# A dense graph-convolution stage whose hardware loop runs 28 supersteps per pass, twice, in place of 4 supersteps, fourteen times

## The diff under test

The loop's body is written out over 28 supersteps (seven rounds of four) in place of four, and the loop makes two passes in place of fourteen. The first four supersteps, the last two and the drain stay as they are, and so does what each superstep does.

```diff
@@ -1562,6 +1562,8 @@
     NT, NQ, NC = S.NT, S.SUPER, CHUNKS
     SLOTS = 4
     BODY = 4
+    LOOPS = 2
+    ROUNDS = (NQ // BODY - 1) // LOOPS
     DUO = 2
@@ -1610,10 +1612,11 @@
             for q in range(BODY):
                 slot(q, 0, q)
-            with eng.Fori(1, NQ // BODY) as i:
-                for a in range(BODY):
-                    slot(i * BODY + a, i, BODY + a)
-            for q in range(NQ // BODY * BODY, NQ + tail):
+            with eng.Fori(0, LOOPS) as i:
+                for t in range(ROUNDS):
+                    for a in range(BODY):
+                        slot(i * (ROUNDS * BODY) + ((t + 1) * BODY + a), i * ROUNDS + (t + 1), BODY + a)
+            for q in range((1 + LOOPS * ROUNDS) * BODY, NQ + tail):
                 slot(q, q // BODY, q)
```

## The computation

```python
ew = _inv_sqrt(out_deg)[row] * w * _inv_sqrt(in_deg)[col]
mf = (x @ W_f.T)[row] * ew[:, None]
y_forward = jax.ops.segment_sum(mf, col, num_segments=n_nodes)
mb = (x @ W_b.T)[col] * ew[:, None]
y_backward = jax.ops.segment_sum(mb, row, num_segments=n_nodes)
y = jnp.concatenate([y_forward, y_backward], axis=-1) + bias_param
```

## Baseline

| | |
|---|---|
| median of three runs | 5715.37 us |
| the profiled execution, its own time | 5716.83 us |
| its span | 5715.0 us |
| mean granted TensorE clock | 0.847 |
| busy: TensorE matmul / VectorE / ScalarE / GpSimd | 4226.1 / 3441.8 / 1657.6 / 2237.6 us |
| the changed stage, from its first `build` to its last `merge` | 3532.38 to 4926.75 us of the span |
| instructions | 87173 |

### Profiler output for the unedited kernel

The page is one execution under the profiler, slowest core; times in us unless marked ns, Lnnn a source line. Parts: engine busy times, 40 slices in busy tenths (PEclk is TensorE's granted clock), DMA queues, the critical chain, the costliest instruction groups (busy, mean ns, idle before and its releaser), DMA issues. The chain is left out here.

```text
span 5715.0 us, 87173 instructions
## 1 busy us (share of the span) xinstructions
PE 4226.1 (74%) x27330; PEld 3044.6 (53%) x27331; DVE 3441.8 (60%) x7230; ACT 1657.6 (29%) x2860; POOL 2237.6 (39%) x2208
## 2 busy tenths in 40 slices
PE   1664777777777777774699932898989898869993
PEld 0442555555555555553588831555555555557882
DVE  5954666666666666669511168887878787760115
ACT  0122333333333333322122253333333333231111
POOL 1716777777777777750144413000000000112220
PEclk9996777777777777775799975999999999959996
DMA  4457666666666666652266523454444444413332
GB/s 103 86 201 190 170 167 167 167 166 167 169 169 169 167 167 167 167 126 77 83 204 212 190 95 96 80 83 73 80 75 77 76 76 76 101 53 132 114 112 97
DMA packets 962997, 735.11 MB, mean 129 GB/s; under 512 B 719230, under 2 KB 848182, under 8 KB 960727
## 3 DMA queue, kind: packets, MB, share of 16 engines
q1 hardware_dynamic: 858631, 441.86, 30.6%
q0 software_dynamic: 104144, 289.95, 18.9%
HBM read 484.24 MB, written 93.26 MB: 101 GB/s over the span
## 5 line engine op out<-in xcount | busy, mean ns | idle before, releaser
L1102 POOL DMA_INDIRECT gat_rows<-h_rows,gat_sources x1664 | 1578.1, 948 | 509.1 <-issue 484.9
L1340 PE MATMUL gat_sum_ps<-gat_rows,gat_onehot 128*128 128x265 f32 x3328 | 1168.7, 510 | 3.0 <-DVE gat_rows L1232 2.3
L1340 PEld LDWEIGHTS gat_sum_ps<-gat_rows,gat_onehot 128*128 128x128 f32 x3328 | 792.0, 250 | 190.4 <-issue 4.9
L1734 ACT CAST gnn_z<-build_ps 128x392 bf16<-128x392 f32 x992 | 475.8, 487 | 961.4 <-PE build_ps L1749 957.1
L1676 DVE TENSOR_TENSOR onehot_low<-dense_codes,dense_iota_bf 128x2048 bf16<-128x2048 bf16 x496 | 604.6, 1219 | 0.4
L1655 POOL DMA_INDIRECT front_rows<-zf_piece_rows,vrow_nodes x62 | 64.2, 1035 | 1345.2 <-PE front_ps L1781 1335.1
L1781 PE MATMUL front_ps<-x_res_wide,front_rows 128*128 128x448 bf16 x2604 | 575.0, 358 | 0.0
L1759 PE MATMUL back_ps<-zb_pieces,gnn_z 128*128 128x384 bf16 x3038 | 572.3, 329 | 0.0
L1749 PE MATMUL build_ps<-onehot_high,onehot_low 128*128 128x49 bf16 x7936 | 367.6, 188 | 261.5 <-DVE onehot_high L1676 143.9
L1749 PEld LDWEIGHTS build_ps<-onehot_high,onehot_low 128*128 128x128 bf16 x7936 | 342.6, 98 | 406.2 <-issue 248.2
L1232 DVE TENSOR_TENSOR gat_rows<-gat_rows,gat_numerators_ps 128x1024 f32<-128x1024 f32 x416 | 502.1, 1207 | 0.0
(11 more groups left out here) (361 smaller groups left out, 5459.5 us busy)
## 6 DMA issues: line engine op xcount, KB each, us to landing
moe_w<-in_L_ffn_W SPq DMA_DIRECT2D x112, 512.0 KB
gat_targets<-gat_step_targets SPq DMA_DIRECT2D x104, 512.0 KB
moe_w<-in_L_ffn_w SPq DMA_DIRECT2D x32, 1024.0 KB
gat_rows<-h_rows,gat_sources POOLq DMA_INDIRECT x1664
moe_taken<-moe_rows_out SPq DMA_DIRECT2D x21, 896.0 KB, 11.1
moe_rows_out<-gat_slot_zeros SPq DMA_DIRECT2D x36, 512.0 KB
gat_flags<-gat_tile_flags SPq DMA_DIRECT2D x104, 128.0 KB
normal_rows<-moe_xn_all SPq DMA_DIRECT2D x14, 896.0 KB, 4.0
```

The costliest lines, as they stand in the source:

```text
L1102: pool.indirect_dma_start(out=g[:, b, t, :], out_offset=None, in_=T.h[:, :], in_offset=bass.IndirectOffsetOnAxis(ap=idx[:, b, t:t + 1], ax ...
L1340: last = pe.matmul(po[:, s % BANKS, 0:W], o[:, b, s * SUB + t, :], g[:, b, s * SUB + t, :], start=t == 0, stop=t == SUB - 1)
L1734: nc.scalar.copy(AT[:, k % 2, :, CHUNK * c:CHUNK * (c + 1)], pb[:, c % 2, 0:CHUNK * NT].rearrange("p (u h) -> p h u", u=CHUNK)).then_inc(a ...
```

## Timing with the edit

Change in run time: -1.9%.

The changed kernel takes 5603.28 us (median of 8 runs, 5601.81 to 5607.08), the kernel before, run beside it, 5714.92 us (5710.28 to 5717.11, 8 runs). The ratio is 0.9807 with a 95% interval of 0.9796 to 0.9818: 111.6 us less. The profiled execution's span is 5601.6 us, mean granted TensorE clock 0.853.

The account below looks back on a forecast made before the run. TensorE was taken to set the pace of the changed stage; twelve of its 13 loop returns go, 12 x 9.09 = 109 us, so 5715.4 - 109 = 5606 us, with a range from 5594 to 5632 us.

Parts of the forecast that it names:

- The price of a return: TensorE's loop in the changed stage: each return costs 9.09 us, 94.17 us per four supersteps against 85.08 without one.
- a stretch of three supersteps: Superstep 4 to 7, without a return: 63.81 us, 21.27 each, so four supersteps take 85.08 us.
- The way to the other side: Long body outruns instruction supply, TensorE stalls every four supersteps, far return costs double: 5724 us; slower by over 0.2%: 0.04.
- the reason: TensorE's idle time at each loop return, 8.09 us in two waits, read as fetching the loop's first instructions again.

## Review

### Why the prediction was right

**The cause: twelve returns of TensorE's loop are gone, at 9.25 us each.** Before, TensorE stood still at each of the loop's 13 returns, first for about 2.4 us and then for about 5.3 us, waiting for nothing that the profile shows (100.7 us in 26 waits); after, at one return (8.6 us in two waits). Four supersteps, one pass of the old loop, took 94.17 us with a return and take 84.92 without one. 12 x 9.25 = 111 us, and 111.6 us were measured, with an interval of 104 to 117 us. With the long body on TensorE alone, and VectorE and ScalarE returning 13 times as before, the kernel took 0.9808 of the time before; the whole change gives 0.9807. With the short body on TensorE alone it took 0.9996.

**The size.** Forecast were 109 us and 5606 us; it became 5603.28 us. The price of a return was put at 9.09 us, with the pace without a return taken from a stretch of three supersteps, which happened to leave out the shortest of the four (21.10 us); with it the price is 9.25. Both sums meet the measured gain within 3 us, which is closer than its interval allows one to claim.

**A price per return, whatever the body's length.** The prediction multiplied one price by the number of returns. With seven passes (six returns) the kernel gained 65.0 us, with one pass (none) 118.3 us: 9.3 and 9.1 us for each return removed, the same within their intervals. The return that is left jumps back over 28 supersteps in place of 4 and costs 9.66 us, little more.

**The way to the other side did not occur.** It was feared that a long written-out body would outrun the supply of instructions. With all 56 supersteps written out TensorE has no wait of this kind at all.

**What the reason lacked.** The prediction read the price as the engine fetching the loop's first instructions again. The packets on the instruction queues bear that out. Queue q8 carried 181 of them, of 16 KB each, in the kernel before and 151 after (packets, MB, share of the 16 DMA engines):

```profile
q8 instruction: 181, 2.97, 0.2%
```

```profile
q8 instruction: 151, 2.47, 0.2%
```

It is 151 with the long body on TensorE alone and 181 with the short body on TensorE alone, so that this queue follows TensorE's loop. Each of the 26 waits of before ends 1.3 to 1.9 us after such a packet has landed, the first wait of a return behind one packet and the second behind the next. The second is no wait for a semaphore: it lies before the last of eight matmuls that the kernel issues one after another without a wait between them. The Trainium skill, in Runtime: NRT & Kernel Launch, section Instruction fetch mechanics, says that a taken branch to a target outside the instructions held forces a DMA fetch before the engine goes on, and that straight runs are fetched ahead; these traces agree, with waits only behind the jump and none in 56 supersteps without one.

But 9.25 us is not a fixed price of the fetch. It depends on where the loop returns, and by the runs it is made up as follows:

| part | us | measured as |
|---|---|---|
| one wait behind the jump | 1.8 | return moved to three quarters of a superstep: 1.79 us |
| a longer first and a second wait at the superstep's end | 3.0 | return at the end, its transpose left out: 4.81 - 1.79 |
| the DMA transpose issued just then | 2.9 | with it 7.75, without it 4.81; within the superstep 4.89 against 1.79 |
| what is left: matmuls at a lower clock, less short waits that fall away | 1.5 | 9.25 - 7.75 |

The transpose adds about 3 us of wait at either place, so that part is shown. In the price of a return it makes 2.8 us at the superstep's end (9.25 against 6.45; by the kernel's time 2.5 us, 5710.87 us with these 13 transposes and 5678.82 without them) and 4.9 us within the superstep (7.09 against 2.16), where the longer wait brought the lower clock with it.

The last part is a remainder. Behind the return at 3971.42 us of the kernel before the clock was granted at 0.50 for 4 us. TensorE's busy time in the stage fell by 28.0 us with the change, 2.3 us for each return that went. Against that, its short waits for VectorE and ScalarE rose from 50.1 us (the last two lines below) to 60.7 us, 0.9 us for each return: there are 47 of either kind before and 58 and 59 after, so the long waits had taken the place of about one of each.

```profile
3971.50:3975.50 4.00, 4.00 (x20) 2.36 (x21) 0.80 (x2) 0.53 (x2) 0.00 (x0) 0.50 0.46 106
```

```profile
PE merge_ps L1768 <- DVE back_rows L1695: 33.1, 47, 1.3
PE build_ps L1749 <- ACT gnn_z L1734: 17.0, 47, 0.4
```

Why TensorE waits for the second packet at the superstep's end is only argued. With the return at three quarters of a superstep a second packet follows too, 3.3 us after the first as at the end without the transpose, and TensorE does not wait for it. One reading is the length of the instructions: at the end 15 matmuls of 49 columns stand behind the jump and are through in 0.6 us, while the other two places have seven matmuls of 384 columns among the first fifteen, which give the next fetch more time. Another is how many instructions behind the jump the first packet still brings, since the runs with the return at the superstep's end all begin the loop at the same place of TensorE's program. No run changed either alone.

### What to carry to other kernels

Where the engine that sets the pace shows pairs of "issue" waits once per pass of a hardware loop, take the price of a return from the pace of the stage (the period with a return, less the same work without one) and multiply it by the returns; a longer body removes them, and the returns of the engines that had slack cost nothing here. Where the body can't grow, move the return: away from a burst on the DMA engines, and, though that part is only argued, ahead of long instructions. Moving TensorE's return to three quarters of a superstep, with the body as short as before, brought the kernel to 0.9839 of its time, and writing out all supersteps to 0.9790.

### What was not expected of the hardware

A DMA transpose in flight lengthened TensorE's wait behind a jump by about 3 us, although the two share no data and no semaphore: 1.79 to 4.89 us within the superstep, 4.81 to 7.75 us at its end. The start of each packet in the traces shows why: the second instruction packet of a return at the superstep's end takes no longer itself (0.93 us with the transpose, 1.11 without it), but it starts later. It starts 6.3 us after the first with the transpose and 3.3 us after it without. In the kernel before, at the return that TensorE leaves at 3971.42 us, the transpose's packets fill the 16 DMA engines from 3964.50 to 3968.95 us and no instruction packet starts; the next 1.05 us have it (packets that start in the window, MB, and their whole time as a share of the window, which can pass 100%):

```profile
q1 hardware_dynamic: 3695, 0.95, 114.9%
```

```profile
q1 hardware_dynamic: 264, 0.07, 206.5%
q8 instruction: 1, 0.02, 5.6%
```

So the fetch stands in line behind the transpose's packets. With the return one eighth into a superstep it is the same: the packet starts 2.3 us after TensorE's wait has begun, where with the return at three quarters it started 1.0 us ahead of it.

The clock made part of the price: with the return one eighth into a superstep, around the end of an idle time of 4.87 us it was granted at 0.57 (the 4 us from 3683 on), and with the return at three quarters, after one of 1.73 us, at 1.00. The length of the wait alone does not decide it: in that second run one wait of 2.06 us was followed by 0.59 (the 4 us from 4396 on) and one of 2.09 us by 1.00 (the 4 us from 4572 on).

And the 13 returns of VectorE and ScalarE cost nothing that can be measured.
